# First attention layer's value product as four 32-column strips, the subtraction behind the maximum, and one tick fewer ahead of the feed-forward

## The edit

- The first layer's value product takes two units at a time, with operands exchanged: 32 columns of values (two heads of 8 dims and a ones column each, for sums) are stationary, 256 columns of probabilities are streamed, and each of the four pairs of heads writes its own strip of 32 PSUM partitions. ScalarE copies the 128x256 result to SBUF, TensorE turns it with two transposes into the upper half of the same bank, and VectorE normalises from there. The transposed probabilities get four slots instead of two, and one copy a unit instead of two halves. The turn is placed a tick later up to tick 13, and from there on at the end of the product's own tick.
- VectorE subtracts directly behind the maximum in all units; before, from unit 12 on, normalisation and statistics came between.
- 14 ticks run alone; tick 14 joins tick 15 in step 0. Tile 1's `x` is rounded at tick 13, not 14.

```diff
-ALONE = 15
+ALONE = 14
+SOON = 1
-BESIDE = {0: (((0, 15),), ((0, 16),)), ...
+BESIDE = {0: (((0, 14), (0, 15)), ((0, 16),)), ...
...
# ScalarE
             def pt_copy(a, n):
                 act.wait_ge(a.pt_done, n + 1)
+                if a.layer == 0:
+                    if n >= 4:
+                        act.wait_ge(a.av_done, n // 2 - 1)
+                    copy(pts[:, a.slot(n)], bank[a.p_bank(n)][:].rearrange("p (j c) -> p j c", c=P)
+                         ).then_inc(a.pts_ready, 2)
+                    return
...
+            def oc_copy(q):
+                a = A[0]
+                act.wait_ge(a.av_done, q + 1)
+                if q:
+                    act.wait_ge(a.turned, q)
+                copy(oc[:], bank[a.v_bank(q)][:, 0:2 * P]).then_inc(a.oc_ready, 1)
...
             def tick0(n):
                 a, (t, u) = A[0], divmod(n, 4)
+                if n % 2 == 0 and 4 <= n < 4 + a.total:
+                    oc_copy(n // 2 - 2)
...
-                if u == 2 and 0 <= t - 2 < TT:
+                if u == 2 and 0 <= t - 2 < TT and t - 2 != SOON:
                     x_high(a, t - 2)
                 if 0 <= n - 1 < a.total:
                     pt_copy(a, n - 1)
                 if n < a.total:
                     exp(a, n)
+                if u == 1 and t - 2 == SOON:
+                    x_high(a, t - 2)
...
# VectorE, in tick0
                 if n < a.total:
-                    done = maximum(a, n)
-                if n < TWO:
-                    shift(a, n, done)
+                    shift(a, n, maximum(a, n))
...
-                if u == 2 and 0 <= t - 2 < TT:
+                if u == 2 and 0 <= t - 2 < TT and t - 2 != SOON:
+                    x_low(a, t - 2)
+                if u == 1 and t - 2 == SOON:
                     x_low(a, t - 2)
...
-                if TWO <= n < a.total:
-                    shift(a, n, done)
# VectorE, in normalise
+                if a.layer == 0:
+                    dve.wait_ge(a.turned, q + 1)
+                    o = bank[a.v_bank(q)][:, 2 * P:4 * P].rearrange("p (i h c) -> p i h c", i=2, h=a.hk)
+                    dims, sums = o[:, :, :, 0:a.d], o[:, :, :, DEN]
...
# TensorE
+            def value_columns(q):
+                a = A[0]
...
+                if a.v_before(q) >= 0:
+                    pe.wait_ge(a.y_done, a.v_before(q) + 1)
+                pe.wait_ge(a.pts_ready, 4 * (q + 1))
+                at = a.slot(2 * q)
+                for j in range(a.npair):
+                    done = nc.tensor.matmul(bank[a.v_bank(q)][CW * j:CW * (j + 1), 0:2 * P], a.values_of(j, q),
+                                            pts[:, at:at + 2, j, :], start=True, stop=True)
+                done.then_inc(a.av_done, 1)
+
+            def turn_values(q):
+                a = A[0]
+                pe.wait_ge(a.oc_ready, q + 1)
+                for i in range(2):
+                    done = nc.tensor.transpose(bank[a.v_bank(q)][:, (2 + i) * P:(3 + i) * P], oc[:, i * P:(i + 1) * P],
+                                               ident[:])
+                done.then_inc(a.turned, 1)
...
                 if n + 1 < a.total:
                     scores(a, n + 1)
-                if 0 <= n - 2 < a.total:
-                    values(a, n - 2)
+                if n % 2 == 0 and 4 <= n < ALONE:
+                    turn_values(n // 2 - 2)
+                if n % 2 and 3 <= n < 3 + a.total:
+                    value_columns((n - 3) // 2)
                 if n < a.total:
                     p_transposes(a, n)
+                if n % 2 and ALONE - 1 <= n < 3 + a.total:
+                    turn_values((n - 3) // 2)
```

More of the change, by code:

```diff
@@ L39 @@
 VW = 72
+CW = 32
+DEN = 8
 VPAD = 80
@@ L65 @@
 X_TWO = 2
-ALONE = 15
+ALONE = 14
+SOON = 1
 WARM = (12, 4, 6, 4)
 ZEROS = 10
-BESIDE = {0: (((0, 15),), ((0, 16),)), 1: (((0, 17),), ()), 2: (((0, 18),), ((0, 19),)), 3: (((0, 20),), ()),
+BESIDE = {0: (((0, 14), (0, 15)), ((0, 16),)), 1: (((0, 17),), ()), 2: (((0, 18),), ((0, 19),)), 3: (((0, 20),), ()),
           4: (((0, 21),), ()), 5: (((0, 22),), ()),
@@ L229, in __init__ @@
         self.av_done = sem(n + "av_done")
+        self.oc_ready = sem(n + "oc_ready")
+        self.turned = sem(n + "turned")
         self.y_done = sem(n + "y_done")
@@ L248, in values_of, with columns, slot @@
     def values_of(self, pair, b):
-        at = (pair * BATCH + b) * VW
-        return self.vbd[:, at:at + VW]
+        w = CW if self.layer == 0 else VW
+        at = (pair * BATCH + b) * w
+        return self.vbd[:, at:at + w]
+    def columns(self, e, start, n):
+        return self.vbd[64 * e:64 * e + 64, 0:4 * BATCH * CW].rearrange("p (j b w) -> p j b w", b=BATCH, w=CW)[
+            :, :, :, CW // 2 * e + start:CW // 2 * e + start + n]
+    def slot(self, n):
+        return n % 4 if self.layer == 0 else n % 2
     def diagonal(self, half, start, step, n):
@@ L356, in build @@
         kbd = sb("kbd", [P, RING, 2, 2, 512], F32R)
-        vbd0 = sb("vbd0", [P, 4 * BATCH * VW + VPAD])
+        vbd0 = sb("vbd0", [P, 4 * BATCH * CW + VPAD])
         vbd1 = sb("vbd1", [P, 2 * BATCH * VW + VPAD])
@@ L400, in build @@
         pt = sb("pt", [P, 2, 512])
-        pts = sb("pts", [P, 2, 4, P])
+        pts = sb("pts", [P, 4, 4, P])
+        oc = sb("oc", [P, 2 * P])
         rc = sb("rc", [P, 2, 16])
@@ L467, in value_ones @@
             for e in range(2):
-                ops.memset(a.diagonal(slice(64 * e, 64 * e + 64), 64 + e, 2, 1), 1.0).then_inc(a.ones_ready, 1)
+                dst = a.columns(e, DEN, 1) if a.layer == 0 else a.diagonal(slice(64 * e, 64 * e + 64), 64 + e, 2, 1)
+                ops.memset(dst, 1.0).then_inc(a.ones_ready, 1)
                 eng.wait_ge(a.ones_ready, e + 1)
@@ L672, in route_difference @@
                                   ).then_inc(R.d_ready, 1)
-            half = 4 * BATCH * VW // 2
+            half = 4 * BATCH * CW // 2
             ops.memset(vbd0[:, half:], 0.0).then_inc(v_zeroed[0], 1)
@@ L731, in value_half @@
                 half = slice(64 * e, 64 * e + 64)
-                copy(a.diagonal(half, e * a.d, 2 * a.d, a.d),
+                copy(a.columns(e, 0, a.d) if a.layer == 0 else a.diagonal(half, e * a.d, 2 * a.d, a.d),
                      ctx_v[half].rearrange("p b (j r) -> p j b r", r=2 * a.d)[:, :, :, e * a.d:(e + 1) * a.d],
@@ L780, in pt_copy @@
                 act.wait_ge(a.pt_done, n + 1)
+                if a.layer == 0:
[4 more added lines that the diff above has]
+                    return
                 if n >= 2:
                     act.wait_ge(a.av_done, n - 1)
-                elif a.layer == 1:
-                    act.wait_ge(A[0].av_done, A[0].total)
+                else:
+                    act.wait_ge(A[0].av_done, 2 * TT)
                 for j in (0, 2):
-                    copy(pts[:, n % 2, j:j + 2, :], bank[a.p_bank(n)][:, j * P:(j + 2) * P].rearrange(
+                    copy(pts[:, a.slot(n), j:j + 2, :], bank[a.p_bank(n)][:, j * P:(j + 2) * P].rearrange(
                         "p (j c) -> p j c", c=P)).then_inc(a.pts_ready, 1)
+            def oc_copy(q):
[4 more added lines that the diff above has]
+                copy(oc[:], bank[a.v_bank(q)][:, 0:2 * P]).then_inc(a.oc_ready, 1)
             def yt_copy(t):
@@ L1007, in normalise @@
                 c, q = chains[a.layer], 2 * t + b2
-                dve.wait_ge(a.av_done, a.units // 2 * (q + 1))
-                o = bank[a.v_bank(q)][:, 0:2 * P].rearrange("p (i c) -> p i c", c=P)
                 rs = rc[:, b2, 0:2 * a.hk].rearrange("p (i h) -> p i h", i=2)
-                c.link(ops.reciprocal(rs, o[:, :, 64:64 + a.hk]))
+                if a.layer == 0:
+                    dve.wait_ge(a.turned, q + 1)
+                    o = bank[a.v_bank(q)][:, 2 * P:4 * P].rearrange("p (i h c) -> p i h c", i=2, h=a.hk)
+                    dims, sums = o[:, :, :, 0:a.d], o[:, :, :, DEN]
+                else:
+                    dve.wait_ge(a.av_done, q + 1)
+                    o = bank[a.v_bank(q)][:, 0:2 * P].rearrange("p (i c) -> p i c", c=P)
+                    dims, sums = o[:, :, 0:64].rearrange("p i (h d) -> p i h d", d=a.d), o[:, :, 64:64 + a.hk]
+                c.link(ops.reciprocal(rs, sums))
                 if b2 == 0 and t >= 2:
@@ L1019, in normalise @@
                         yt[po, t % 2].rearrange("p (h i g d) -> p i h g d", h=a.hk, i=2, g=2)[:, :, :, g2, :],
-                        o[pi, :, 0:64].rearrange("p i (h d) -> p i h d", d=a.d),
+                        dims[pi],
                         rs[pi].unsqueeze(3).to_broadcast([64, 2, a.hk, a.d]), ALU.mult)
@@ L1183, in route_low @@
                                   wts[0:EXPERTS, :].bitcast(F32), ALU.subtract).then_inc(R.wt_lo, 1)
-            ops.memset(vbd0[:, 0:4 * BATCH * VW // 2], 0.0).then_inc(v_zeroed[0], 1)
+            ops.memset(vbd0[:, 0:4 * BATCH * CW // 2], 0.0).then_inc(v_zeroed[0], 1)
             dve.wait_ge(x_loaded[0], 16)
@@ L1305, in values @@
```

(16 more changed lines are left out.)

## The program it belongs to

```python
def _L0_xattn_ref(q, k, v):          # 32 query heads of 8, 8 key heads of 8
    qh = q.reshape(B, S, KV, G, D).transpose(0, 2, 3, 1, 4)
    scores = jnp.einsum('bkgsd,bktd->bkgst', qh, kh) / scale
    weights = jax.nn.softmax(scores, axis=-1)
    out = jnp.einsum('bkgst,bktd->bkgsd', weights, vh)
    return out.transpose(0, 3, 1, 2, 4).reshape(B, S, E)

x = x + jnp.tanh(g_xattn[0]) * _L0_xattn_ref(_layernorm(x), ctx_512, ctx_512)
x = x + jnp.tanh(g_ffn[0])   * _L0_ffn_ref(_layernorm(x), ...)
x = x + jnp.tanh(g_xattn[1]) * _L1_xattn_ref(_layernorm(x), ctx_512, ctx_512, Wc, bc)
x = x + jnp.tanh(g_ffn[1])   * _L1_ffn_ref(_layernorm(x), ...)
```

## The kernel as it stood

| | before |
|---|---|
| median of 3 runs | 403.24 us |
| the profiled execution's own time | 403.13 us |
| its span in the profile | 401.0 us |
| TensorE matmul busy (PE) | 374.6 us (93%) |
| TensorE weight loads (PEld, overlap PE) | 326.1 us (81%) |
| VectorE busy (DVE) | 297.8 us (74%) |
| ScalarE busy (ACT) | 230.4 us (57%) |
| GpSimd busy (POOL) | 184.3 us (46%) |
| granted TensorE clock | 0.999 |
| matmuls of the value products, both layers (line 1314) | 384 records, 48.4 us |

### Profiler output for the unedited kernel

The page is one execution under the profiler, slowest core; times in us unless marked ns, Lnnn a source line. Parts: engine busy times, 40 slices in busy tenths (PEclk is TensorE's granted clock), DMA queues, the critical chain, the costliest instruction groups (busy, mean ns, idle before and its releaser), DMA issues.

```text
span 401.0 us, 6954 instructions
## 1 busy us (share of the span) xinstructions
PE 374.6 (93%) x2252; PEld 326.1 (81%) x2252; DVE 297.8 (74%) x600; ACT 230.4 (57%) x463; POOL 184.3 (46%) x209
## 2 busy tenths in 40 slices
PE   6799899999989898989999999999999999999996
PEld 5588789999879887868788878888878888888885
DVE  6689688798878867787677767676876766666674
ACT  4789876567656453665656464544555455554531
POOL 5978454413654112567453254554434435353520
PEclk9999999999999999999999999999999999999999
DMA  5911101110001000233231313233233354333201
GB/s 129 269 34 53 51 13 50 52 47 0 2 4 25 16 13 2 78 101 104 94 105 52 108 43 103 67 112 110 78 99 134 106 164 131 112 119 124 87 1 52
DMA packets 22732, 30.51 MB, mean 76 GB/s; under 512 B 10985, under 2 KB 13801, under 8 KB 22697
## 3 DMA queue, kind: packets, MB, share of 16 engines
q1 hardware_dynamic: 22424, 29.81, 24.9%
q10 hardware_dynamic: 272, 0.26, 0.2%
HBM read 27.57 MB, written 1.18 MB: 72 GB/s over the span
## 4 chain that ended last, share of the span: by engine, by line
PE 52%; DVE 4%; issue 1%; ACT 1%; DVEq 0%; ACTq 0%
PE bank L1417 15%; PE bank L1419 15%; PE bank L1418 15%; PE bank L1314 1%; PE bank L1295 1%; PE bank L1337 1%; PE bank L1275 1%; DVE h_t L1120 1%; DVE t_t L1103 1%; PE bank L1507 1%; DVE t_t L1093 1%; DVE hl L1125 1%; DVE mx L993 0%; ACT wts L728 0%; ACT qt L728 0%
## 5 line engine op out<-in xcount | busy, mean ns | idle before, releaser
L618 POOL TENSOR_TENSOR wl<-wraw,wh 128x768 fp32r<-128x768 f32 x48 | 88.9, 1851 | 92.6 <-DVE hl L1125 92.6
L1417 PE MATMUL bank<-xh,wh 128*128 128x512 f32 (+1 forms) x280 | 105.5, 377 | 2.8 <-DVE t_t L1093 2.5
L1419 PE MATMUL bank<-xh,wl 128*128 128x512 f32 (+1 forms) x280 | 99.8, 356 | 0.0
L1418 PE MATMUL bank<-xl,wh 128*128 128x512 f32 (+1 forms) x280 | 99.7, 356 | 0.0
L728 ACT ACTIVATE hh<-h_t 128x512 fp32r<-128x512 f32 (+1 forms) x72 | 40.2, 559 | 79.0 <-DVE h_t L1120 69.1
L1125 DVE TENSOR_TENSOR hl<-h_t,hh 128x512 fp32r<-128x512 f32 (+1 forms) x72 | 46.8, 650 | 24.1 <-ACT hh L728 23.8
L1417 PEld LDWEIGHTS bank<-xh,wh 128*128 128x128 f32 x280 | 52.8, 188 | 10.9 <-issue 3.2
L1093 DVE SCALAR_TENSOR_TENSOR t_t<-s_t,bank 128x512 f32<-128x512 f32 (+1 forms) x72 | 42.9, 595 | 23.4 <-ACT s_t L872 23.1
L1419 PEld LDWEIGHTS bank<-xh,wl 128*128 128x128 f32 x280 | 52.7, 188 | 7.8
L1418 PEld LDWEIGHTS bank<-xl,wh 128*128 128x128 f32 x280 | 52.9, 189 | 6.8
L1417 PE MATMUL bank<-hh,wh 128*128 128x512 f32 (+1 forms) x140 | 50.1, 358 | 1.4 <-DVE hl L1125 1.4
(11 more groups left out here) (122 smaller groups left out, 577.1 us busy)
## 6 DMA issues: line engine op xcount, KB each, us to landing
wraw<-w SPq DMA_DIRECT2D x54, 384.0 KB, 3.1
msk<-wt_out SPq DMA_DIRECT2D x14, 256.0 KB
kbd<-khl SPq DMA_DIRECT2D x80, 8.0 KB
kbd<-khl SPq DMA_DIRECT2D x40, 16.0 KB
x<-x_in SPq DMA_DIRECT2D x2, 256.0 KB, 3.6
ctx_v<-ctx_in SPq DMA_DIRECT2D x2, 256.0 KB, 6.5
x<-x_in SPq DMA_DIRECT2D x1, 512.0 KB, 5.9
out<-x SPq DMA_DIRECT2D x4, 128.0 KB, 3.2
```

The source lines that it names most:

```text
L618: ops.tensor_tensor(wl[:, slot, :], src, wh[:, slot, :].bitcast(F32), ALU.subtract).then_inc(F.w_split, 1)
L1417: nc.tensor.matmul(o, wh[:, slot, w_sl], rh, start=first, stop=False, skip_group_check=reopened)
L1418: nc.tensor.matmul(o, wh[:, slot, w_sl], rl, start=False, stop=False, skip_group_check=reopened)
L1419: return nc.tensor.matmul(o, wl[:, slot, w_sl], rh, start=False, stop=stop, skip_group_check=reopened)
```

## A guess before measuring

TensorE was taken to set the pace in steps 0 to 17, no single engine ahead of step 0. Gains of 6 us from the value product and 1 us from subtraction and tick gave 403.2 - 7 = 396.2 us, range 391.5 to 402.8.

## Measured

The edit cost 1.2% of the run time.

The change makes the kernel slower: 407.76 us (median of 4 runs, 406.62 to 409.72) against 403.10 us; the ratio is 1.0120 with a 95% interval of 1.0079 to 1.0161. The profiled execution took 407.42 us, its span 405.3 us.

The account below looks back on a forecast made before the run.

Parts of the forecast that it names:

- the strips overlap: First-layer value product: four strips writing different output partitions overlap, 0.65 us taken; with two transposes about 1.0 us a pair, against about 2.0.
- 6 of the 10 us freed on TensorE: Steps 0 to 17, beside the feed-forward: ten pairs free TensorE of some 10 us, of which 6 us count as gain.
- The other limit that was named: Beside the feed-forward: VectorE's 63.8 us and about 2 more for the moved tick would fill 95% of a 68 us stage.
- ScalarE's copies, 0.3 us more a pair: ScalarE exchanges two pairs of copies (1.3 us) for two of 512 columns (0.63 each) and one of 256 (0.33).
- the 4 us held back: Part of TensorE's some 10 us not counted as gain, for VectorE's load, ScalarE's copies and the longer chain to the transpose.
- the earlier subtraction and the tick moved beside step 0: One tick fewer alone only moves work; with the earlier subtraction, which feeds the exponential sooner, 1 us gain was counted.
- the strongest way to slower: Strips run one behind the other, 1.7 us plus 0.35 of transposes against 2.0, copy wait exposed: near 404.5 us; slower 0.14.

## Review

### Why the prediction was wrong

The forecast was 396.2 us, 7 us faster; measured were 407.76 us, 4.7 us slower. The main cause is ScalarE's new copy of the product out of PSUM, 16 times 0.37 us, together with what waits for it. With that copy left out and the two transposes behind it kept, the kernel took 404.31 us: 3.7 us, or 0.92% of the 1.20% lost, come back. With neither copy nor transposes it took 402.63 us. So the two cost 5.8 us, and the strips, with the merged copies of the probabilities, brought 2.3; the other parts of the change, at 0.41% slower by themselves, added the rest of the loss.

- **That the strips overlap, at 0.6 to 0.7 us a pair of units: right.** They took 0.64 us for eight records, and the two transposes 0.44 us: 1.08 us a pair where 1.0 was forecast and the old product took 2.0. The Trainium skill (TensorE: Matmul & The Clock Gate, Measured speedup vs the span model) gives 2.38 for three column strips. This trace agrees, with a like figure for four: two float32 products of 256 columns one behind the other took 0.86 us before, so four would take 1.72, and 1.72 / 0.64 is 2.7.
- **That 6 of the 10 us freed on TensorE would be realised, because TensorE sets the pace beside the feed-forward: this step failed.** The run with neither copy nor transposes shows the product's worth without its price: 402.63 us against 404.90 us with the old values and all else changed, 2.3 us. TensorE was busy 74.1 of 78.3 us there, but a good part of its old value products filled time in which it would have waited for exponentials, gate results or keys. In the run with neither, it waits 6.4 us for exponentials between 14 and 125 us (2.4 before), and one wait of 2.44 us for keys moved by DMA is new. The granted clock then fell to 0.50 for 3.4 us, which may hide a part of the gain. The other limit that was named, VectorE at 65.8 of 68 us, is 97% and not the stated 95%; that changes nothing here.
- **That ScalarE's copies, 0.3 us more a pair, and the longer way from product to normalisation fit into the 4 us held back, and cost nothing ahead of step 0 since no single engine sets the pace there: this failed too, and it turned the sign.** Equal busy times of three engines (23 of 26.7 us each) don't mean that there is slack in the path that runs through all of them. The result of the strips goes from TensorE to ScalarE, back to TensorE and then to VectorE, and the next exponential waits for VectorE. Unit 13's exponential, in the last tick ahead of step 0, came at 44.30 us; without the copy at 43.09 us, without copy and transposes at 41.50 us. The five copies ahead of it are 1.8 us. From step 0 to step 14 the change took 70.8 us, without the copy 68.9, without both 67.8. The net of busy time that was counted (one copy more, two half copies merged) is not the price of a step put into such a path.
- **That the earlier subtraction and the tick moved beside step 0 bring about 1 us: wrong.** Alone, with the old values, they took 404.90 us, 0.41% slower than before. Unit 13's exponential does come 0.75 us sooner, but step 0 now has three ticks, and its scores wait 1.59 us for keys still on their way, behind which the granted clock fell to 0.50 for 3.4 us; the first gated result came 0.83 us later.
- **That the strongest way to slower is strips in a row, with the wait for ScalarE's copy on top (404.5 us): the wrong half was stressed.** The strips overlap; the copy and the transposes were enough, and by more than that time.

Of the new waits in the profile after the change, none can be called the cause by its size. VectorE waited 6.9 us for the transposes. A kernel without that wait took 408.31 us, no less, but its normalisation read SBUF in place of PSUM, and its multiplies took 0.54 us in place of 0.29, 8.1 us more in all. Up to the longest of them the exponentials came as much as 1.1 us sooner than with the change. So that wait did cost in the ticks alone, and how much in all isn't shown. TensorE waited 4.0 us for the copy ahead of the transposes. A kernel with the copy and without transposes took 408.18 us, with the same longer multiplies, so it doesn't show that the copy's time on ScalarE alone is to blame. With the subtraction behind the normalisation again, the tick back ahead of step 0 and tile 1's `x` rounded later, the strips took 418.92 us, as VectorE's 15.2 us of waiting then stood between maximum and subtraction; the loss begins at the first unit whose subtraction comes late.

The Trainium skill (TensorEngine Tiling (Array Packing), PSUM Bottleneck) says that after tiling has sped up TensorE, the copy out of PSUM may become the bottleneck, and advises to share it between ScalarE and VectorE. The trace agrees with the first half as far as this: matmuls are down by 6.8 us of busy time, and 3.7 us come back when the copy is left out. No run here moved the copy to VectorE.

What stays open: how the copy's 3.7 us divide between its own 0.37 us each on ScalarE (where it also waits for the product, 2.2 us in three waits) and the waits of TensorE and VectorE for it; and what of the 0.41% of the other parts is the wait for keys, and what the lower clock behind it.

### What to carry to other kernels

Before work is taken off the busiest engine, follow its result from engine to engine to the next instruction that waits for it, and don't go by busy sums: here three engines had the same sum, and the path through all of them grew by a copy and two transposes. A faster product that needs such a detour is a bad exchange, even where it saves TensorE 0.9 us a pair for a copy of 0.37 us. When many new waits appear at once, take them away one at a time, and look whether what stands in their place costs the same: in two of the runs here a buffer in SBUF in place of PSUM made VectorE's multiplies 0.25 us longer on average, and the total could no longer tell which wait was the cause.

### What the runs showed of the hardware

Four matmuls of 32 stationary columns each, on four strips of output partitions, ran at the same time in float32 with a different streamed operand each: 0.64 us for all, where two such products one behind the other had taken 0.86 us before. TensorE's weight loads paused about 0.36 us ahead of most of these products with nothing in the profile that they waited for (15 times, 5.3 us in all; no such pause of the matmuls is listed). That this is the price of a switch into strips isn't shown:

```profile
PEld bank L1366 <- issue: 5.3, 15, 0.4
```

VectorE's multiplies with both operands in SBUF took longer beside GpSimd operations that read two SBUF operands: of the 32 in the kernel whose normalisation doesn't wait for the transposes, 13 took 0.36 to 1.83 us, and all 13 overlap such an operation in time; the 18 that overlap none took 0.28 to 0.29 us, and so did one that overlaps one for only 0.19 us. With the first operand in PSUM, as with the change, the 14 that overlap one took 0.28 to 0.29 us too.

TensorE's granted clock fell to 0.50 (1.2 GHz) for 3.4 us shortly behind a wait of TensorE for keys, in two profiles: idle from 46.31 to 47.90 us and low from 48.05 us, and idle from 45.55 to 47.99 us and low from 49.73 us. A wait of 0.97 us for the same keys, with the copy left out, was followed by no fall, and in two other profiles the clock fell near 44 us without a wait for keys. So what brings it about isn't shown.
